# Update stage of a graph-network and mixture-of-experts kernel: router folded into the second weight, rows normalised per batch, both copies of a row sent together

### What is the reference?

```
h = layernorm(x)                                       # 6250 nodes x 256, float32
m = silu(concat(h[src], h[dst], d2) @ mW1 + mb1)       # 100000 edges
m = silu((layernorm(m) * ln_g + ln_b) @ mW2 + mb2)
agg = segment_sum(m, src)
y = silu(concat(h, agg) @ uW1 + ub1) @ uW2 + ub2
x = x + h + y                                          # x1 below
h2 = layernorm(x)                                      # the tokens
logits = h2 @ router_w.T                               # 8 experts, top 2, shares made to sum to 1
out = x + h2 + sum_k share_k * (gelu(h2 @ w1[e_k] + b1[e_k]) @ w2[e_k] + b2[e_k])
```

### What was edited?

- The router weight, with its column means taken off, is multiplied into `uW2` on the chip at the start of `update`, and the 8 columns are appended to it, so that the product with `uW2` is 264 wide and gives the logits before they are scaled by 1/std. The logits of `x + h + ub2` come with `xh_rows`, which are 264 wide; `nodes_and_sort` makes them with 8 more columns in its first product and one more VectorE instruction per bin.
- The turn of the normalised bin and the product with the router weight in `update` go away. `uW1`'s second half and `uW2` are loaded during `messages`, the router weight at the start.
- Top 2 is picked on unscaled logits, from step +6 on in place of +10. 1/std is taken once per batch on GpSimd; ScalarE normalises the rows of a batch in place of VectorE.
- A row carries its token number and its best expert. Both copies of it are the same, and GpSimd sends them one behind the other, from step +10 on in place of +13. `experts` works out where an answer goes: token number plus (this expert is not the best one), one VectorE instruction per tile.
- The 4 MB of expert weights are loaded at bin 3R in place of bin R-1 (R is the depth of the ring of input rows).

```diff
@@ nodes_and_sort, ScalarE queue
+            for c in range(KC):
+                act.dma_start(w1a[:, c, D:DE], t["L0_ffn_router_w"][:, c * P:(c + 1) * P].rearrange("e p -> p e")
+                              ).then_inc(params_in, 16)
...
@@ nodes_and_sort, VectorE, for each bin
+                nc.vector.scalar_tensor_tensor(out=xh_out[0:BIN, k, D:DE], in0=ps_a[k][0:BIN, D:DE],
+                                               scalar=gain_h[0:BIN, i:i + 1], in1=bias_l[0:BIN, :], op0=ALU.mult,
+                                               op1=ALU.add).then_inc(outs_ready, 1)
@@ messages, SyncE queue
+            sp.dma_start(router["u1b"][:], by_chunks(t["L0_gnn_uW1"][D:2 * D, :])).then_inc(router["in"], 16)
+            sp.dma_start(router["u2"][:, :, 0:D], by_chunks(t["L0_gnn_uW2"])).then_inc(router["in"], 16)
@@ update, SyncE queue
-            for dst, src in ((u1b, by_chunks(t["L0_gnn_uW1"][D:2 * D, :])), (u2, by_chunks(t["L0_gnn_uW2"]))):
-                sp.dma_start(dst[:], src).then_inc(weights_in, 16)
-            for c in range(KC):
-                sp.dma_start(rw[:, c, :], t["L0_ffn_router_w"][:, c * P:(c + 1) * P].rearrange("e p -> p e")
-                             ).then_inc(weights_in, 16)
...
-                if n == R - 1:
+                if n == 3 * R:
                     for m, name in enumerate(("L0_ffn_w1", "L0_ffn_w2")):
@@ update, GpSimd
-            def normal(g):
+            def normal(b):
-                hold(pool, stats_ready, g + 2)
+                s, size = BATCHES[b]
+                hold(pool, stats_ready, s + size)
...
-                    send(s + i, 0, first_landed[b % 2])
-                    if b:
-                        count = BATCHES[b - 1][1]
-                        for j in range(count):
-                            if j == i - 1 or (i == size - 1 and j >= i):
-                                send_second(b - 1, j)
+                    pool.wait_ge(h2_ready, s + i + 1)
+                    for k in range(2):
+                        send(s + i, k)
@@ update, ScalarE
-                g = n - 8
-                if due(g):
-                    act.wait_ge(h2_turned, g + 1)
...
-                    nc.scalar.activation(h2_t[:, g % TURNED], turned_view(ps_ht), ACT.Copy).then_inc(h2_t_ready, 1)
...
-                b = batch_at(n, SEND + BATCH)
+                b = batch_at(n, 9)
                 if b is not None:
                     s, size = BATCHES[b]
-                    act.wait_ge(first_landed[b % 2], landed(b, 2))
-                    nc.scalar.activation(node_rows[0:BIN, s:s + size, D:D + 1].bitcast(I32),
-                                         ids[0:BIN, 1, s:s + size].rearrange("p (b o) -> p b o", o=1), ACT.Copy
-                                         ).then_inc(second_named, 1)
+                    act.wait_ge(shift_ready, b + 1)
+                    for g in range(s, s + size):
+                        nc.scalar.activation(node_rows[0:BIN, g, 0:D], x1[0:BIN, g % XR, 0:D], ACT.Identity,
+                                             bias=shift[0:BIN, g:g + 1], scale=rstd[0:BIN, g:g + 1]
+                                             ).then_inc(h2_ready, 1)
@@ update, TensorE
-                    product(ps_y[g % 2][0:BIN, 0:D], act1_t[:, g % TURNED], u2).then_inc(y_ready, 1)
-                g = n - 8
-                if due(g):
...
-                    product(ps_l[0:BIN, 0:E], h2_t[:, g % TURNED], rw).then_inc(l_ready, 1)
-                g = n - 7
-                if due(g):
...
-                    turn(ps_ht, node_rows[0:BIN, g, 0:D]).then_inc(h2_turned, 1)
+                    product(ps_y[g % 2][0:BIN, 0:DE], act1_t[:, g % TURNED], u2).then_inc(y_ready, 1)
@@ update, VectorE
-                    nc.vector.tensor_scalar(node_rows[0:BIN, g, 0:D], x1[0:BIN, g % R, :], mv[0:BIN, g, 0:1],
-                                            rstd[0:BIN, g:g + 1], ALU.subtract, ALU.mult).then_inc(h2_ready, 1)
...
@@ experts, VectorE, for each tile
+                    nc.vector.scalar_tensor_tensor(out=y_at[:, k % X, :], in0=x[:, k % X, :, D + 1],
+                                                   scalar=e_ids[:, ds(e, 1)], in1=x[:, k % X, :, D],
+                                                   op0=ALU.not_equal, op1=ALU.add)
```

More of the change, by code:

```diff
@@ L63 @@
 XROW = D + 4
+DE = D + EXPERTS
+XR = 12
 MOE_SHIFT = 8
@@ L105, in gnn_ffn @@
         ident = whole.enter_context(nc.sbuf_tensor("ident", [P, P], F32))
+        router = {
+            "rwc": whole.enter_context(nc.sbuf_tensor("rwc", [P, KC, EXPERTS], F32)),
+            "in": whole.enter_context(nc.semaphore("update_weights_in")),
+            "u1b": nc.alloc_sbuf_tensor_at("u1b_early", [P, KC, D], F32, offset=UPDATE_W),
+            "u2": nc.alloc_sbuf_tensor_at("u2_early", [P, KC, DE], F32, offset=UPDATE_W + 4 * KC * D),
+        }
         with ExitStack() as edges:
@@ L117, in gnn_ffn @@
             }
-            used = nodes_and_sort(nc, t, dram, node_rows, ident, kept)
-            messages(nc, dram, node_rows, ident, kept, used)
+            used = nodes_and_sort(nc, t, dram, node_rows, ident, kept, router)
+            messages(nc, t, dram, node_rows, ident, kept, used, router)
         dram["by_expert"] = nc.dram_tensor("by_expert", (EXPERTS * (REGION + MOE_TILE), XROW), F32).ap()
-        dram["y_rows"] = nc.dram_tensor("y_rows", (2 * ROWS + 2 * EXPERTS * MOE_TILE, D), F32).ap()
+        dram["y_rows"] = nc.dram_tensor("y_rows", (2 * ROWS + 4 * EXPERTS * MOE_TILE, D), F32).ap()
         with ExitStack() as rest:
@@ L139, in gnn_ffn, with nodes_and_sort @@
                 w["b2"] = weights.enter_context(nc.sbuf_tensor("b2", [P, EXPERTS, D], F32))
-                update(nc, t, dram, node_rows, ident, w, shares, spread, tile_e, tile_off)
+                update(nc, t, dram, node_rows, ident, w, shares, spread, tile_e, tile_off, router)
                 experts(nc, dram, node_rows, ident, w, shares, spread, tile_e, tile_off, out)
-def nodes_and_sort(nc, t, dram, node_rows, ident, kept):
+def nodes_and_sort(nc, t, dram, node_rows, ident, kept, router):
     a_hi, a_lo, slots = kept["a_hi"], kept["a_lo"], kept["slots"]
@@ L188, in nodes_and_sort @@
         u_out = sb("u_out", [P, 2, D])
-        xh_out = sb("xh_out", [P, 2, D])
+        xh_out = sb("xh_out", [P, 2, DE])
+        ubcol = sb("ubcol", [P, KC])
+        ub_wide = sb("ub_wide", [P, KC, BIN])
+        bias_l = sb("bias_l", [P, EXPERTS])
+        gain_h = sb("gain_h", [P, BINS])
         with ExitStack() as early:
@@ L292, in nodes_and_sort @@
         ps_t = [banks[:, k * 512:k * 512 + KC * BIN] for k in range(2)]
-        ps_a = [banks[:, (2 + k) * 512:(2 + k) * 512 + D] for k in range(2)]
+        ps_a = [banks[:, (2 + k) * 512:(2 + k) * 512 + DE] for k in range(2)]
         ps_b = [banks[:, (4 + k) * 512:(4 + k) * 512 + D] for k in range(2)]
@@ L353, in nodes_and_sort @@
         w2_centred = sem("w2_centred")
+        router_mul = sem("router_mul")
+        router_step = sem("router_step")
+        gain_ready = sem("gain_ready")
         w2_split = sem("w2_split")
@@ L614, in _ @@
             pe.matmul(ps_n[:, 0:D], ones[0:1, :], minus_c[:], start=False, stop=True).then_inc(c_mul, 1)
+            for c in range(KC):
+                mm = pe.matmul(ps_c[:, D:DE], ones[:], w1a[:, c, D:DE], start=(c == 0), stop=(c == KC - 1))
+            mm.then_inc(router_mul, 1)
+            pe.wait_ge(router_step, 2 * KC)
+            for c in range(KC):
+                mm = pe.matmul(ps_c[0:BIN, DE:DE + EXPERTS], ub_wide[:, c, :], w1a[:, c, D:DE], start=(c == 0),
+                               stop=(c == KC - 1))
+            mm.then_inc(router_mul, 1)
             def turn(i):
@@ L874, in _ @@
             nc.vector.tensor_tensor(kept["w2_lo"][:], w2[:], kept["w2_hi"][:].bitcast(F32), ALU.subtract)
+            dve.wait_ge(router_mul, 1)
+            for c in range(KC):
+                nc.vector.scalar_tensor_tensor(out=w1a[:, c, D:DE], in0=ps_c[:, D:DE], scalar=-1.0 / D,
+                                               in1=w1a[:, c, D:DE], op0=ALU.mult, op1=ALU.add
+                                               ).then_inc(router_step, 1)
+                nc.vector.tensor_scalar(ub_wide[:, c, :], ones[:, 0:BIN], ubcol[:, c:c + 1], None, ALU.mult
+                                        ).then_inc(router_step, 1)
+            dve.wait_ge(router_step, 2 * KC)
+            nc.vector.tensor_copy(router["rwc"][:], w1a[:, :, D:DE])
+            dve.wait_ge(router_mul, 2)
+            nc.vector.tensor_copy(bias_l[0:BIN, :], ps_c[0:BIN, DE:DE + EXPERTS]).then_inc(gain_ready, 1)
             def normed(i):
@@ L967, in nodes_and_sort, with messages @@
         return used
-def messages(nc, dram, node_rows, ident, kept, used):
+def messages(nc, t, dram, node_rows, ident, kept, used, router):
     a_hi, a_lo, slots, iota = kept["a_hi"], kept["a_lo"], kept["slots"], kept["iota"]
@@ L1310, in _, with update @@
             pipeline(dve, step, 10, turns=2)
```

(129 more changed lines are left out.)

118 lines of the change are left out of this document (60 added, 58 removed).

### Where does the old version spend its time?

How to read it: one execution, slowest core, us unless ns; L and a number is a source line. 1 busy time by engine, 2 the same in 40 slices (tenths; PEclk the granted TensorE clock), 3 DMA queues, 4 the chain that set the end, 5 groups by cost and what they waited for, 6 DMA issues and landing times. The chain is left out here.

```text
span 2563.9 us, 56273 instructions
## 1 busy us (share of the span) xinstructions
PE 1934.6 (75%) x13310; PEld 1771.9 (69%) x13311; DVE 1876.9 (73%) x5582; ACT 1687.6 (66%) x3541; POOL 1572.0 (61%) x1690
## 2 busy tenths in 40 slices
PE   0000498004999999999999999999999969829980
PEld 0000387003999999999999999999998857719980
DVE  9996276023888888888888888888888737737766
ACT  5431021014999999999999999999998725418860
POOL 0006777746777777777777777777777416745660
PEclk9999999556999999999999999999999989959995
DMA  5000144004444443333344434434445564444548
GB/s 168 0 0 9 48 144 131 6 12 134 119 117 111 119 116 117 114 117 117 112 118 116 117 113 118 117 112 119 115 117 111 60 192 137 138 130 132 160 141 302
DMA packets 172180, 286.78 MB, mean 112 GB/s; under 512 B 36711, under 2 KB 95103, under 8 KB 171828
## 3 DMA queue, kind: packets, MB, share of 16 engines
q0 software_dynamic: 60672, 139.93, 19.8%
q1 hardware_dynamic: 102372, 137.91, 18.5%
q10 hardware_dynamic: 9040, 7.85, 1.0%
HBM read 222.33 MB, written 63.01 MB: 111 GB/s over the span
## 5 line engine op out<-in xcount | busy, mean ns | idle before, releaser
L1090 POOL DMA_INDIRECT landed<-b_rows,dst_row x838 | 815.5, 973 | 243.5 <-issue 230.4
L1222 PE MATMUL ps_z<-w_hi,t_hi 128*128 128x256 f32 x1676 | 547.4, 327 | 0.1
L1246 DVE TENSOR_TENSOR node_rows<-node_rows,ps_agg 126x256 f32 x838 | 350.3, 418 | 213.0 <-PE ps_agg L1209 211.4
L1223 PE MATMUL ps_z<-w_lo,t_hi 128*128 128x256 f32 x1676 | 468.9, 280 | 0.0
L1224 PE MATMUL ps_z<-w_hi,t_lo 128*128 128x256 f32 x1676 | 468.2, 279 | 0.0
L1130 ACT ACTIVATE rows<-rows,shift,rstd_m 128x256 f32<-128x256 f32 x838 | 455.4, 597 | 0.0
L1209 PE MATMUL ps_agg<-msgs,onehot 128*126 128x256 f32 x1676 | 430.4, 379 | 0.0
L481 POOL DMA_INDIRECT sorted_edges<-pay,place x245 | 241.0, 984 | 278.9 <-DVE place L828 199.3
L1148 ACT ACTIVATE t_hi<-ps_rt 128x512 fp32r<-128x512 f32 x419 | 250.2, 597 | 125.5 <-PE ps_rt L1197 125.0
L1222 PEld LDWEIGHTS ps_z<-w_hi,t_hi 128*128 128x128 f32 x1676 | 316.2, 189 | 12.6 <-DVE t_lo L1299 1.1
L1223 PEld LDWEIGHTS ps_z<-w_lo,t_hi 128*128 128x128 f32 x1676 | 315.9, 188 | 10.7
(11 more groups left out here) (318 smaller groups left out, 3774.8 us busy)
## 6 DMA issues: line engine op xcount, KB each, us to landing
onehot_t<-tile_words SPq DMA_DIRECT2D x209, 252.0 KB
x_e<-by_expert SPq DMA_DIRECT2D x56, 260.0 KB, 2.9
landed<-b_rows,dst_row POOLq DMA_INDIRECT x838
y_back<-y_rows SPq DMA_DIRECT2D x49, 252.0 KB
b_rows<-b_out SPq DMA_DIRECT2D x50, 126.0 KB
u_rows<-u_out SPq DMA_DIRECT2D x50, 126.0 KB
xh_rows<-xh_out SPq DMA_DIRECT2D x50, 126.0 KB
u_row_up<-u_rows SPq DMA_DIRECT2D x50, 126.0 KB
```

The source lines that it names most:

```text
L1090: nc.gpsimd.indirect_dma_start(landed[r % LAND][:, i, :], None, dram["b_rows"], bass.IndirectOffsetOnAxis(ap=dst_row[:, r, i:i + 1], axis= ...
L1222: pe.matmul(z, t_hi[:, k, i, c, :], w2_hi[:, c, :], start=(c == 0), stop=False)
L1223: pe.matmul(z, t_hi[:, k, i, c, :], w2_lo[:, c, :], start=False, stop=False)
L1246: nc.vector.tensor_tensor(sums, sums, ps_agg[r % 2][0:BIN, i * D:(i + 1) * D] .rearrange("p (o f) -> p o f", o=1), ALU.add).then_inc(added, 1)
```

### How fast was the old version?

| | us |
|---|---|
| time, median of 3 | 2565.94 (2563.83 to 2569.85) |
| time of the profiled execution | 2565.64, span 2563.9 |
| `update` issues its first work | 2051.8 |
| first matmul of `update` | 2058.1 |
| last send ends | 2285.4 |
| first load of `experts` on the closing chain | 2298.4 |
| TensorE busy, 2250 to 2300 | 2.44 of 50 |
| GpSimd busy, 400 to 770 (sends of the sort) | 248.35 of 370 |
| TensorE / VectorE busy, 2350 to 2400 (`experts`) | 49.89 / 36.79 of 50 |

### What was expected?

In update, TensorE bounds the steady part before the change and GpSimd's sends after it. The last send ends 47 us earlier and additions cost 2: 2565.9 - 47 + 2 = 2521 us, between 2503 and 2541.

### Did it help?

Run time stayed within half a per cent, down by 0.46%.

| | before | after |
|---|---|---|
| time, median | 2565.94 us (2563.83 to 2570.29, 7 runs) | 2554.36 us (2550.54 to 2559.56, 7 runs) |
| ratio after / before | | 0.9954, 95% interval 0.9942 to 0.9967 |
| span of the profiled execution | 2563.9 | 2552.8 |
| first send of the sort | 203.84 | 209.69 |
| `messages` issues its first work | 599.1 | 606.1 |

The kernel is 0.46% faster, 11.6 us by the medians, where 45 us had been forecast. `update` takes 207.1 us from its first work to the end of its last send, and took 233.6: 26.5 us gained. But it begins 11.7 us later, and from its first load on `experts` takes 270.4 us in place of 266.7.

A forecast was written before the change was run, and what follows sets the result against it.

The forecast's parts named there:

- 45 us had been forecast: Whole kernel: 2565.9 us, less 47 for an earlier last send in update, plus 2 for additions, gives 2521 us.
- 148 had been forecast: Run of sends in update: 143 us of GpSimd work plus 5 for waits, from 2090 to 2238 us.
- a step would fall from 3.2 us to TensorE's 2.2 to 2.6, and GpSimd's sends become the bound: Update's steady part: without the router product and its turn, steps fall to 2.2 to 2.6 us and GpSimd becomes the bound.
- some 143 us of its own, as forecast: GpSimd in update: 100 sends, 103.7 us plus about 30 of issue, and 12 powers, roughly 13 us: 143 without a gap.
- the 0.6 to 1.0 us per step that the forecast took off for them: TensorE in update: removing the router product, 27.3 us of records, and its turn takes a step from 3.2 to 2.2 to 2.6.
- the strongest case that the forecast named against itself: Update: engine round trips hold steps at 3.2 us, sends end no earlier, 106 small instructions add time: 2586 us; slower, chance 0.04.
- what the forecast said of the end: Update's end: last places known near 2255 us, sends go on another 30 because half waited for first copies to land.
- the first send would come at 2090 us: Update's opening: first send at step 11 instead of 14 and, with the loads moved, at 2090 us.
- 5 us cover the waits on the weight load and the blank store: Middle of update's sends: 5 us for waits on the 4 MB weight load and the blank rows' store; last send 2238.
- the additions and early loads cost 2 us: 50 small VectorE instructions beside the sort's sends, 56 in experts, and the early loads: 2 us charged for all.

### Why the change gave 12 us and not the 45 forecast

**The main cause.** The change gained 26.5 us in the update stage (233.6 to 207.1 us, from its first work to the end of its last send) and lost 11.7 us before that stage, most of it by loads placed at the heads of earlier stages (9.1 us came back when those were moved). In the stage the run of sends, from the first to the end of the last, took 180.9 us where 148 had been forecast. Of these 33 us, 15.6 are a wait behind a 5 MB load in one piece: with that load in 16 pieces the sends took 165.3 us. The other 17.3 are further waits of GpSimd for VectorE, since the pace of the bins, which should have fallen, stayed at 3.2 us. With all three groups of loads moved (and the split of the expert weights begun 6 steps later), the kernel took 2530.8 us (ratio to before 0.9849, 0.9832 to 0.9866) against 2554.4 for the change as made (0.9954, 0.9942 to 0.9967) and 2521 forecast.

**That a step would fall from 3.2 us to TensorE's 2.2 to 2.6, and GpSimd's sends become the bound: wrong.** The work was counted rightly. TensorE went from 45.72 busy us in 50 to 38.73 (2150 to 2200 us). GpSimd has some 143 us of its own, as forecast (103.7 and 30 make 134 and not 130 for the sends, but at 1.28 us from one to the next they take 128; 12.7 us of powers, which give a batch its 1/std, and 2.9 of companions come on top). That would be 2.9 us for each of 50 bins. But from bin 20 to bin 45 a bin took 3.33 us before the change and 3.22 after (the split of the expert weights runs beside most of these bins in both). GpSimd did not set this pace: in each of the first ten of 12 batches its first send starts 0.83 to 0.94 us after VectorE has finished the batch's places, the row numbers that the sends need. Nor did it hold VectorE up: VectorE uses a batch's powers 5 to 9 us after GpSimd has made them (20 us in the batch with the long gap).

TensorE, ScalarE and VectorE wait for one another. The waits from 2140 to 2225 us in the kernel after (us in total, times, longest):
```profile
ACT act_up L1624 <- DVE act_up L1800: 22.6, 21, 2.5
PE ps_st L1655 <- ACT act_t_up L1617: 18.3, 26, 1.9
DVE x_up L1828 <- PE ps_y L1660: 11.9, 14, 1.6
```
Which of these waits sets the pace, no run tested. TensorE's share is small. When a turn and a product like those that the change had removed were put back on TensorE as work that nobody reads, so without the round trip of the old ones, in the kernel with the loads moved, a bin took 3.33 us in place of 3.16 and the time rose by 6 us (2530.8 to 2537.0; 0.9849 to 0.9886 by the ratios, which is 9 us). At the 0.6 to 1.0 us per step that the forecast took off for them, it would have been 30 to 50 us.

So the strongest case that the forecast named against itself, a step held at 3.2 us by round trips between the engines, came true as to the step. What it concluded from that, sends that end no earlier, did not: they ended 14.8 us earlier, late start included.

**Where the 26.5 us came from.** VectorE's sum for the first bin comes 2.3 us after the stage's first work in place of 9.8 (7.5 us gained). The 49 steps to the last bin's sum take 166.6 us in place of 169.7 (3.1 us), a wait for the 5 MB load in both. From that sum to the end of the last send it is 38.1 us in place of 54.0 (15.9 us). The last part bears out what the forecast said of the end: when the last places were known (at 2258.7 us before the change, not near 2255), 20 sends were left before it and 12 after it, and the sends ended 26.7 and 16.6 us later.

**That the first send would come at 2090 us: right as a number, wrong as a sum.** It came at 2089.7. But the stage began 11.7 us later than the forecast had it, and the first send came 12.0 us sooner after that beginning (26.2 for 38.2); with the load of the expert weights put back into the opening it came after 40.1. That the two misses cancel is luck.

**That 5 us cover the waits on the weight load and the blank store: too small.** A single gap between sends is 20.35 us long. SyncE's queue issues the expert weights and biases for 14.6 us, the input rows of the next bins stand behind them, a ring of four bins runs dry, and VectorE waits 15.16 us for the row. Loaded in 16 pieces, one per bin, the same bytes left a gap of 6 us in that place, none over 6.80 anywhere, and the time fell to 2540.5 us. Loaded at bin 3 as before the change, they put the first send off by 13.9 us and shortened the run of sends by 13.9, with the time unchanged (2552.8 us, 0.9945 against 0.9954). So the wait is old; the change moved it from the opening, where the forecast took it away, to the middle, where the forecast put in too little.

The Trainium skill's page "DMA: Bandwidth & Descriptors" says, in "Queues, rings and completion order", that on each DMA engine the descriptors of a ring are consumed in ring order. The trace fits that but does not single it out: the row behind the 5 MB was already issued 15 us late, at 2110.83 us, and VectorE had it at 2116.41.

**That the additions and early loads cost 2 us: some 10 to 12, ahead of the stage.** The stage began 11.7 us late, and 9.9 and 9.5 in two other profiles with all the early loads in place. The cost was looked for in VectorE's 106 small instructions; the larger part is in the loads. (a) The router weight is loaded in 4-byte pieces from ScalarE's own instruction stream. ScalarE stood in the issue of the loads behind them, 7.75 us for two loads that had taken 1.09, and started to compute at 17.46 us in place of 7.43; the sort's first send came at 209.69 in place of 203.84. With those two loads issued after ScalarE's part of the sort, it came at 203.83, and the ratio was 0.9923 (0.9905 to 0.9942). (b) The update weights, loaded at the head of the messages stage, cost it some 3 us: 1456.1 to 1458.3 us in four profiles with them there, 1453.5 to 1455.0 in three with them at a later chunk, 1452.7 before the change. The times do not resolve this one. (c) The expert stage takes 3.7 us more from its first load on (270.4 for 266.7), but seven profiles of kernels with the same expert stage have 268 to 275 us, so this is not resolved. Its one new VectorE instruction per tile is a candidate, 0.22 us for each of 56; no run isolated it.

The Trainium skill's page "DMA: Bandwidth & Descriptors" says, in "Rules for kernel authors", that a strided last dimension lowers to one descriptor per element. The DMA view of the first 100 us, before and after, agrees with that:
```profile
DMA packets 8995, 10.79 MB, mean 108 GB/s; under 512 B 820, under 2 KB 8480, under 8 KB 8864
```
```profile
DMA packets 11363, 10.80 MB, mean 108 GB/s; under 512 B 3188, under 2 KB 10848, under 8 KB 11232
```
2368 small packets were added for 10 KB; the new loads hold 2 x 1024 + 2 x 128 = 2304 elements of 4 bytes.

**The account.** The forecast of 2521 us missed, on the profiled execution, by +11.7 (late stage), -12.0 (first send sooner in it), +32.9 (run of sends: 15.6 the load, 17.3 the pace), -0.1 (from the last send to the expert stage's first load) and +3.7 (expert stage), less the 2 us allowed for additions: 34 us, against 33 measured.

What stays open: which wait between TensorE, ScalarE and VectorE holds the step at 3.2 us, 1.2 us of the late start, and whether the expert stage is slower at all.

### What carries over to other kernels?

Before a step is said to follow its busiest engine, look at what the other engines wait for: here TensorE lost 7 of 46 busy us in 50, and the step went from 3.33 to 3.22 us.

Price a moved load twice: by the bytes that stand ahead of the next small load in its queue, set against the depth of the ring that it feeds, and by the time that its issue takes from the engine that issues it. If a large load is moved from an opening into a steady stage in one piece, the wait goes with it; here 16 pieces among the rows took most of it away. A forecast for one stage needs the start of that stage as a term of its own, since small loads put at the heads of earlier stages can shift it.

### What did the runs show of the hardware that was not expected?

Two loads of 4 KB each in 4-byte pieces took 2.48 us to issue, and two loads of 512 bytes behind them 7.75 us in place of 1.09; ScalarE, which issued them, computed nothing until 17.46 us. Behind 4 MB of weights SyncE spent 6.14 us to issue a bias load of 1 MB, 6.30 us on two of 4 KB and 3.62 us on a row of 126 KB, where such a row takes 0.39 us otherwise.
